# Rows of full visits on ACT's transfer queue, and a sorted tile's copies earlier in the sync engine's order

### Which function is being tuned?

```python
def ffn(h, gate_w, gate_b, w1, b1, w2, b2):       # E=8 experts, D=256, F=1024, 12500 tokens
    x = h.reshape(T, D)
    probs = softmax(x @ gate_w + gate_b)
    idx = argmax(probs); prb = probs[idx]
    one_hot = jax.nn.one_hot(idx, E)
    pos = (cumsum(one_hot, axis=0) * one_hot).sum(-1) - 1      # place in the expert's queue
    kept = pos < C                                             # C = ceil(1.25 * T / E)
    buf = zeros((E, C, D)).at[idx, pos].set(x, mode='drop')
    hmid = relu(einsum('ecd,edf->ecf', buf, w1) + b1)
    ybuf = einsum('ecf,efd->ecd', hmid, w2) + b2
    return nan_to_num(ybuf[idx, pos] * (prb * kept))

x = x + segment_sum(layernorm(x)[src] * edge_weight, dst) @ W.T + b     # 212500 edges
x = x + ffn(layernorm(x), ...)
```

### What was edited?

The rows of the 89 full visits are loaded by ACT, at the same event `hl` of ACT's own order; the last 16 visits' rows stay with the sync engine. The event `cp` of a tile goes from the head of its sixth third to the end of its fifth.

```diff
-        stage = [starts.get(t - s) for s in range(7)]
+        stage = [starts.get(t - s) for s in range(6)]
...
-        if stage[6] is not None and stage[6] < c - 1:
-            events.append(("cp", stage[6]))
...
         if stage[2] is not None:
             events.append(("tn", stage[2]))
+        if stage[5] is not None and stage[5] < c - 1:
+            events.append(("cp", stage[5]))
...
             def rows(v):
                 sp.wait_ge(s_plan, v + 1)
                 row = planned(v, 1, ROWS - P)
-                if v < FULL:
-                    scattered_to(sp, AFTER[v])
-                else:
-                    scattered_to(sp, NT - 1)
-                    sp.wait_ge(s_pads, 16 * E8)
-                    sp.wait_ge(s_gate, GATES)
-                if v >= FULL:
-                    sp.wait_ge(s_n1, NT)
-                elif v >= HBUFS:
-                    sp.wait_ge(s_z, v + 1 - HBUFS)
+                scattered_to(sp, NT - 1)
+                sp.wait_ge(s_pads, 16 * E8)
+                sp.wait_ge(s_gate, GATES)
+                sp.wait_ge(s_n1, NT)
                 sp.dma_start(rows_at(v), hbuf[bass.ds(row, P), :]).then_inc(rows_sem(v), 16)
...
-                elif kind == "hl":
+                elif kind == "hl" and key[0] >= FULL:
                     rows(key[0])
...
+            def full_rows(v):
+                act.wait_ge(s_plan, v + 1)
+                row = act.snap(nc.values_load(
+                    plan_i[0:1, 4 * v + 1:4 * v + 2], engines=[mybir.EngineType.Activation], min_val=0,
+                    max_val=ROWS - P, skip_runtime_bounds_check_because="the plan picks one of the queues"))
+                scattered_to(act, AFTER[v])
+                if v >= HBUFS:
+                    act.wait_ge(s_z, v + 1 - HBUFS)
+                act.dma_start(rows_at(v), hbuf[bass.ds(row, P), :]).then_inc(rows_sem(v), 16)
...
+                elif kind == "hl" and key[0] < FULL:
+                    full_rows(key[0])
```

### What does the profiler show before the change?

How to read it: one execution, slowest core, us unless ns; L and a number is a source line. 1 busy time by engine, 2 the same in 40 slices (tenths; PEclk the granted TensorE clock), 3 DMA queues, 4 the chain that set the end, 5 groups by cost and what they waited for, 6 DMA issues and landing times.

```text
span 2887.8 us, 38064 instructions
## 1 busy us (share of the span) xinstructions
PE 2032.9 (70%) x10160; PEld 1306.5 (45%) x10160; DVE 1298.4 (45%) x6670; ACT 1014.4 (35%) x2026; POOL 1689.9 (59%) x1774
## 2 busy tenths in 40 slices
PE   2333455556888777777877777777777787787788
PEld 1111233334555554444444444444544455455677
DVE  7766232334545444344444434434444444444433
ACT  6666222223434333333333333332333333333221
POOL 6666665555555565655666655656555556663445
PEclk9999955566888988788788888887888888988899
DMA  6565345556565664546446454645555464664457
GB/s 222 188 198 163 93 132 152 151 145 211 179 191 174 190 203 142 163 135 200 138 144 207 140 195 140 203 129 175 165 191 161 138 199 151 191 202 158 146 185 265
DMA packets 172813, 494.84 MB, mean 171 GB/s; under 512 B 48181, under 2 KB 86837, under 8 KB 149894
## 3 DMA queue, kind: packets, MB, share of 16 engines
q0 software_dynamic: 84960, 231.11, 27.0%
q1 hardware_dynamic: 70404, 235.95, 24.9%
q10 hardware_dynamic: 17234, 25.32, 2.5%
HBM read 596.46 MB, written 141.13 MB: 255 GB/s over the span
## 4 chain that ended last, share of the span: by engine, by line
PE 47%; another core or an unknown queue 16%; issue 15%; DVE 12%; ACT 8%; ACTq 0%; SPq 0%; DVEq 0%; DMA 0%; POOL 0%; POOLq 0%
PE ps L1075 12%; PE ps L953 8%; PE ps L1045 8%; PE ps L962 5%; PE ps L1054 3%; PE ps L993 2%; PE ps L1063 2%; PE ps L1031 2%; PE ps L1013 2%; DVE hmid L1433 1%; DVE wsl L1246 1%; ACT pairs L822 1%; ACT hmid L870 1%; DVE wsl L1232 1%
## 5 line engine op out<-in xcount | busy, mean ns | idle before, releaser
L699 POOL DMA_INDIRECT msg<-normed,src_sb x1457 | 1386.6, 952 | 962.2 <-DVE aggT L1290 427.6
L953 PE MATMUL ps<-msg,onehot 128*32 128x256 f32 x3322 | 439.8, 506 | 93.5 <-issue 72.2
L1075 PE MATMUL ps<-wsl,hmid 128*128 128x256 f32 x1680 | 451.7, 428 | 53.4 <-issue 29.2
L1075 PEld LDWEIGHTS ps<-wsl,hmid 128*128 128x128 f32 x1680 | 354.2, 217 | 131.1 <-issue 68.0
L1290 DVE TENSOR_TENSOR aggT<-aggT,ps 128x192 f32 x293 | 103.9, 355 | 686.9 <-PE ps L962 340.9
L822 ACT COPY pairs<-ps 128x256 f32<-128x256 f32 x293 | 108.9, 372 | 794.7 <-remote 379.4
L1045 PE MATMUL ps<-wsl,hTf 128*128 128x512 f32 x680 | 373.6, 700 | 16.4 <-issue 9.2
L962 PE MATMUL ps<-shift,pairs 128*128 128x96 f32 x1172 | 234.3, 333 | 193.9 <-ACT pairs L822 135.4
L962 PEld LDWEIGHTS ps<-shift,pairs 128*128 128x128 f32 x1172 | 197.8, 233 | 307.1 <-ACT pairs L822 187.1
L953 PEld LDWEIGHTS ps<-msg,onehot 128*32 128x32 f32 x3322 | 140.8, 129 | 273.0 <-issue 222.7
L699 POOL DMA_INDIRECT msg<-in_x,src_sb x204 | 196.6, 964 | 101.7 <-issue 55.6
(11 more groups left out here) (148 smaller groups left out, 2851.1 us busy)
## 6 DMA issues: line engine op xcount, KB each, us to landing
wsl<-in_wsecond SPq DMA_DIRECT2D x105, 1152.0 KB
wsl<-in_wfirst SPq DMA_DIRECT2D x105, 1028.0 KB
rows_by_expert<-tiles_by_expert SPq DMA_DIRECT2D x752, 130.0 KB
msg<-normed,src_sb POOLq DMA_INDIRECT x1457
xrow<-in_x SPq DMA_DIRECT2D x97, 128.0 KB
wsl<-in_x SPq DMA_DIRECT2D x24, 512.0 KB
normed<-wsl ACTq DMA_DIRECT2D x24, 512.0 KB
tiles_by_expert<-srow ACTq DMA_DIRECT2D x94, 130.0 KB
```

The source lines that it names most:

```text
L699: pool.indirect_dma_start(out=msg[:, m + j, :], out_offset=None, in_=x if t < RAW else ln_dram, in_offset=bass.IndirectOffsetOnAxis(ap=src ...
L953: last = nc.tensor.matmul(ps[h * QWIN:(h + 1) * QWIN, t % 2, 0:D], onehot[:, j, :], msg[:, j, :], start=i == 0, stop=i == QUARTERS[q][h] - 1)
L1075: last = nc.tensor.matmul(ps[:, Y, 0:D], hmid[:, c, :], w2_at(v % 2)[:, c, :], start=c == 0, stop=c == FC - 1)
```

### What were the times without the change?

| | us |
|---|---|
| median of 3 runs | 2879.02 (2868.36 to 2884.14) |
| the profiled execution, its own time | 2889.66 |
| its span | 2887.8 |
| PE busy | 2032.9 (70%) |
| GpSimd busy | 1689.9 (59%) |
| DVE busy | 1298.4 (45%) |
| ACT busy | 1014.4 (35%) |
| chain of waits | PE 47%, another core or an unknown queue 16%, issue 15%, DVE 12%, ACT 8%, sync queue 0% |

### What was expected?

The prediction took PE's chain of matmuls and what PE waits for as the bound, with the sync engine late nowhere that matters. It summed 2879 + 5 (ACT's added work) - 0 (sync engine's gain) = 2884 us, 8 in 10 between 2860 and 2916.

### Faster or slower?

Slower: a run takes 0.53% more time than it did.

| | before | after |
|---|---|---|
| median of 42 runs each, us | 2882.52 (2847.33 to 2906.71) | 2892.23 (2875.26 to 2913.5) |
| ratio | | 1.0053, 95% interval 1.0037 to 1.007 |
| the profiled execution, its own time | 2889.66 | 2884.01 |

By the ratio the change costs 0.0053 x 2882.5 = 15 us (11 to 20); the medians alone differ by 9.7 us. Single runs of one kernel lie over 30 us apart, so the one profiled execution of after happens to be shorter than that of before. The traces show what happens in a group, not the 15 us.

A forecast was written before the change was run, and what follows sets the result against it.

The forecast's parts named there:

- That the earlier copies and the freed sync engine are worth nothing: Sync engine's queue: without the rows, copies and what follows start about 2 us sooner, but are needed much later; counted 0 us.
- That ACT pays at most 2 us a visit, taken from the sync engine's spacing: ACT, mostly between pair copy and table load: register load, waits and issue for 89 visits' rows, at most about 2 us each.
- That an ordinary group swallows it and some 25 of the 89 visits do not: ACT ahead of the exponent: 2.01 us idle swallows the addition; where visits outpace groups, some 25 of 89, nothing is idle.
- That a tenth to a half of the exposed time reaches PE, 5 us in the likeliest case: From ACT to PE: of some 25 visits' 2 us each, a tenth to a half arrives, 5 to 25 us; 5 taken.
- the forecast's own 5 to 25 us: Range for ACT's added time reaching PE, from some 25 visits at 2 us and a tenth to a half.
- the range of 2860 to 2916: Whole kernel's time in us, predicted to lie in this range with 8 in 10.
- the likeliest case, within 0.5%: Whole kernel: time after within 0.5% of before, chance 0.43, against 0.24 for faster and 0.33 for slower.
- The way to a faster kernel, copies and loads brought forward in the early stretch: Early stretch: freed sync engine ends DVE and ACT waits, 1 us a group, about 2860 us; faster by over 0.5%: 0.24.

### Why was the prediction right about the direction and too low on the size?

The main cause of the measured 0.53% (15 us) is that ACT (ScalarE) gives 0.53 us a visit, 47 us over 89 visits, to waits, register work and the issue of a transfer at a place in its order where later work is waiting behind it. When ACT did just that for four unused columns, and the sync engine kept the rows and the copies their place, the kernel took 1.0052 times the time before (1.0026 to 1.0078). With three such issues a visit it was 1.0098 times (1.0064 to 1.0132).

A group is the work of one tile of 128 nodes, and a visit takes 128 rows of one expert's queue through both layers. The issue stands behind the pair copy, in which ACT takes a sum from PE, and ahead of the exponent of the gate, which starts with a load of ACT's function table.

- *That the earlier copies and the freed sync engine are worth nothing.* Right, within what the intervals can tell. Over the groups the copies start 1.5 us and the second weights 1.2 us sooner behind the first weights (medians), and with the copies moved alone the kernel took 1.0009 times the time before (0.998 to 1.0038). With the rows moved alone, which frees the sync engine, it was 1.0061 (1.0031 to 1.0092), no better than the 1.0052 with the sync engine left as it was. A difference of some 0.3% either way would not show in these intervals. The Trainium skill, page DMA: Bandwidth & Descriptors, section Issuing engines are not separate DMA queues, says that starting transfers from several engines only saves the time in which the issuing sequencer starts them, which is usually small beside the transfer. This case agrees as far as the saving goes: the sync engine got 1.5 us ahead at the copies, and the kernel wasn't faster for it.
- *That ACT pays at most 2 us a visit, taken from the sync engine's spacing.* A bound, and far too wide: the trace after has 0.53 us. The register load of 0.28 us runs under the work ahead of it, and the sync engine's 2 us held pauses of its own.
- *That an ordinary group swallows it and some 25 of the 89 visits do not.* This is the step that failed. One group with 2.01 us of idle time ahead of the exponent stood for all. In the trace before, between 680 and 2660 us, 42 of 77 exponents start with no idle time at all behind their table load, and between 960 and 1880 us, in ordinary groups, 17 of 35. Nor did the idle time of the other groups swallow anything that can be seen: ACT's idle time ahead of the table loads rose from 1.7 to 44.2 us, and that between them and the exponents was 99.9 us before and 101.7 us after, in one trace each.
- *That a tenth to a half of the exposed time reaches PE, 5 us in the likeliest case.* The term was mis-sized. Of all 47 us of ACT time 15 us (11 to 20) arrived, a third; if only 42 of 77 visits count as exposed, that is 26 us, and 15 us are over half of it, where the forecast had taken the lowest value, a tenth. The errors worked against each other, a price per visit four times too high, too few visits exposed and too small a part of each reaching PE. That 15 us lie within the forecast's own 5 to 25 us is luck to that extent, and the 5 us that it took are a third of what was measured. 2892.23 us lies in the range of 2860 to 2916, but the likeliest case, within 0.5%, missed, if by little.
- *The way to a faster kernel, copies and loads brought forward in the early stretch.* Nothing of it can be seen: neither with the copies moved alone nor with both.

Part of the cost may depend on where in ACT's order the issue stands. When ACT loaded the rows at the end of the third (a third of a group), where it mostly waits for PE, the kernel took 1.002 times the time before (0.9987 to 1.0053). That is less by its middle value, but not by its interval, so it supports the cause and doesn't show it by itself.

TensorE's granted clock isn't behind the cost: the medians were 0.841 of full speed for the kernel before and between 0.840 and 0.841 both with the rows moved alone and with one issue of four columns. It was 0.838 with the copies moved alone, which cost nothing that can be told, and 0.835 with three issues a visit.

Three things stay open. The price of ACT's time isn't one number: one issue a visit, 47 us, cost 15 us, three issues, about 140 us, cost 29 us (19 to 38, a part of which may be the lower clock), and sixteen small copies a visit at the same place, 142 us, cost 17 us (7 to 27). The intervals of the last two overlap, and for three issues three times the price of one isn't excluded, but by the changed kernel's price (11 to 20 us for 47 us) the copies would have cost at least 33 us. With both of the longer additions ACT's idle time between table load and exponent was 38.2 and 33.3 us, and in the kernels with one issue or none it was 67.8 to 101.7 us; so a part of the longer additions went into idle time, which fits their lower price and wasn't tested. Second, in the kernel with one issue the small transfers' own traffic wasn't taken apart from their issue; it raised the share of the transfer engines' time that ACT's queue takes from 2.5 to 2.7%. And by which of the works behind it (the exponent, the next pair copy, the relu) ACT's delay gets to PE can't be read from one trace each, with single runs over 30 us apart.

### What carries over to other kernels?

An issue of a transfer isn't free for a compute engine: ACT gave 0.53 us each time, and a third of it reached the end of the kernel though ACT was only 35% busy. Before such work is moved from an engine whose queue hardly shows in the chain of waits to one that does, count over the whole trace how often the receiving engine's next instruction starts with no idle time, rather than looking at one group. The count says whether there is something to pay, not how much: here it was 42 of 77. If the work must move, try it where that engine is about to wait for another; here that came out lower by its middle value, 6 us instead of 15, which isn't clear of noise.

### What did the runs show of the hardware?

- A register load, waits and the issue of 128 rows with an address from a register take 0.53 us between two instructions of ACT: 0.34 us is the issue (0.339 to 0.550), and it was 0.34 us for four columns of each row (0.339 to 0.375) as well as for 260. Between 16 and 1040 bytes a row, the bytes didn't set it.
- The register load on ACT took 0.28 us (0.277 to 0.694) and ran during the work ahead of it in 81 of 89 cases. With two visits behind one another the second load came behind the first issue, and the pair took 1.43 us.
- Sixteen copies of one column took 1.59 us back to back, 0.1 us each, though one is shown as 0.19 us long.
- A load of ACT's function table took 1.28 us each of 97 times. In the trace before it started 0.02 us behind the instruction ahead of it, and 42 of 77 exponents started 0.01 to 0.03 us behind its end.
